# Bias folds moved into the second attention, and wider rings in the expert tiles

### Which function is being tuned?

```python
def _moe_mlp(xn, gate_w, w1, b1, w2, b2):
    T = xn.shape[0]
    logits = xn @ gate_w
    top_logits, top_idx = jax.lax.top_k(logits, TOP_K)          # TOP_K = 2
    top_gates = jax.nn.softmax(top_logits, axis=-1)
    gates = jnp.zeros((T, EXPERTS), xn.dtype).at[jnp.arange(T)[:, None], top_idx].set(top_gates)
    h = jax.nn.gelu(jnp.einsum('td,edh->teh', xn, w1) + b1, approximate=False)   # 192 -> 768
    y = jnp.einsum('teh,ehd->ted', h, w2) + b2                                   # 768 -> 192
    return jnp.einsum('ted,te->td', y, gates)
```

### What was edited?

The eight folds run in turns 5 to 12 of the second attention, one in each turn; for that w1 of experts 5, 6 and 7 is loaded first into staging buffers, which are then loaded again with other experts. Their results are added to b1 in one operation at the end of the second attention. In the expert stage the rings of gelu's output, h_hi and h_lo have six chunks instead of three, the up-projection has four banks instead of three, and the transposed rows have one bank instead of two. The h_hi copy moves from VectorE to ScalarE. The order of each engine's turn is new: all six down-projections of a tile lie in one turn, one turn later than most did, and GpSimd takes a tile's targets ahead of the scatter.

```diff
@@ second attention, VectorE and TensorE
             dve.wait_ge(running_ready, n_seq)
+            dve.wait_ge(mix.folded, N_EXP)
+            nc.vector.tensor_tensor(mix.b1[:], bank_e[:, 2 * P:2 * P + N_EXP * HC], mix.b1_raw[:], ALU.add)
...
+            def fold(t, u):
+
+                if isinstance(t, int) and FOLD_AT <= t < FOLD_AT + N_EXP:
+                    wait(pe, x1_ready, t)
+                    mix.fold(nc, pe, bank_e, given.norm2, t - FOLD_AT)
...
                 run(transpose_prob, 1, 0, 0)
+                run(fold, 2)
                 run(transpose_o, 2)
                 run(project, 0, 1)
 
-            pipeline(pe, n_seq, turn, AHEAD + 2, 4)
+            pipeline(pe, n_seq, turn, AHEAD + 6, 4)
             pe.wait_ge(x1_ready, n_seq)
             table.spread(nc, pe, bank_st[0][:, 0, :], prob[0][:, 0, 0:2, :], ident)
-            for e in range(mix.FOLDED):
-                mix.fold(nc, pe, bank_e, given.norm2, e)
@@ class Mixture
+    FOLDS = tuple(range(STAGES, N_EXP)) + tuple(range(AHEAD, STAGES)) + tuple(range(AHEAD))
...
+    def load_all(self, eng, A):
+
+        for e in range(self.STAGES, N_EXP):
+            self.load_first(eng, A, e)
+        for e in range(self.AHEAD, self.STAGES):
+            self.load(eng, A, e)
+        for e in range(self.AHEAD):
+            eng.wait_ge(self.folded, e + 1)
+            self.load(eng, A, e)
@@ experts
-    DEPTH = 3
+    DEPTH = 4
...
-    hf = ring("hf", [P, TILE], F32, DEPTH)
-    h_hi = ring("h_hi", [P, TILE], F16, DEPTH)
-    h_lo = ring("h_lo", [P, TILE], F16, DEPTH)
+    hf = ring("hf", [P, TILE], F32, HC)
+    h_hi = ring("h_hi", [P, TILE], F16, HC)
+    h_lo = ring("h_lo", [P, TILE], F16, HC)
...
-    bank_x, bank_h, bank_y, bank_t = psum[0:2], psum[2:2 + DEPTH], psum[5:7], psum[7]
+    bank_x, bank_h, bank_y = psum[0], psum[1:1 + DEPTH], psum[5:7]
@@ experts, GpSimd
-                run(scatter, 3)
                 run(targets, 0)
+                run(scatter, 2)
@@ experts, ScalarE
+            def h_high(j, u, c):
+                k = j * HC + c
+                act.wait_ge(gelu_ready, k + 1)
+                wait(act, chunk_used, k - HC + 1)
+                nc.scalar.copy(h_hi[c][:], hf[c][:]).then_inc(h_hi_ready, 1)
...
-                run(gelu, 2, 3)
-                run(gelu, 2, 4)
-                run(take_x, 0)
                 run(gelu, 2, 5)
+                run(h_high, 2, 0)
+                run(h_high, 2, 1)
+                run(h_high, 2, 2)
                 run(gelu, 1, 0)
                 run(gelu, 1, 1)
+                run(h_high, 2, 3)
+                run(take_x, 0)
                 run(gelu, 1, 2)
+                run(h_high, 2, 4)
+                run(gelu, 1, 3)
+                run(h_high, 2, 5)
+                run(gelu, 1, 4)
@@ experts, VectorE
-                run(add_bias, -4)
-                run(load_expert, 1)
+                run(load_expert, 3)
+                run(h_low, 2, 0)
                 run(gates_of, 0)
-                run(h_high, 1, 3)
-                run(h_low, 1, 3)
...
+                run(h_low, 2, 1)
+                run(h_low, 2, 2)
+                run(h_low, 2, 3)
+                run(add_b2, 3)
+                run(h_low, 2, 4)
+                run(gate_y, 3)
+                run(h_low, 2, 5)
@@ experts, TensorE
             def turn(run):
-                run(fold, -3)
                 run(recall_expert, 3)
                 run(recall_expert, 2)
                 run(load_expert, 1)
-                run(up, 2, 2)
-                run(down, 3, 5)
-                run(up, 2, 3)
-                run(up, 2, 4)
-                run(down, 2, 0)
-                run(down, 2, 1)
-                run(up, 2, 5)
-                run(transpose_x, 0)
-                run(down, 2, 2)
-                run(down, 2, 3)
-                run(up, 1, 0)
-                run(up, 1, 1)
-                run(down, 2, 4)
+                run(down, 3, 0)
+                run(up, 2, 4)
+                run(up, 2, 5)
+                run(down, 3, 1)
+                run(down, 3, 2)
+                run(up, 1, 0)
+                run(down, 3, 3)
+                run(up, 1, 1)
+                run(up, 1, 2)
+                run(transpose_x, 0)
+                run(down, 3, 4)
+                run(down, 3, 5)
+                run(up, 1, 3)
```

More of the change, by code:

```diff
@@ L149, in phases @@
         with ExitStack() as ctx:
-            experts(nc, A, ident, ident16, half_pow, given.norm2, psum, route, mix, table, out, lambda n, s, d: sb(n, s, d, ctx), sem)
+            experts(nc, A, ident, ident16, half_pow, psum, route, mix, table, out, lambda n, s, d: sb(n, s, d, ctx), sem)
 def first_attention(nc, A, h_all, ident, ident16, ones_rows, neg_low, half_pow, pairs, given, route, sb, sem, n_seq):
@@ L948, in second_attention @@
     AHEAD = 3
+    FOLD_AT = 3
     def hi_lo(u):
@@ L961, in _ @@
             mix.load_consts(nc, sp, A, route.tiles)
-            for e in range(mix.STAGES):
-                mix.load(sp, A, e)
+            mix.load_all(sp, A)
             sp.wait_ge(tokens_ready, 2)
@@ L972, in _ @@
                 sp.wait_ge(mix.lo_ready, 3 * e + 3)
-                sp.wait_ge(mix.folded, e + 1)
+                sp.wait_ge(mix.folded, N_EXP)
                 mix.load(sp, A, mix.STAGES + e)
@@ L1565 @@
     EARLY = 2
-    FOLDED = 3
+    AHEAD = N_EXP - STAGES
+    FOLDS = tuple(range(STAGES, N_EXP)) + tuple(range(AHEAD, STAGES)) + tuple(range(AHEAD))
     def __init__(self, h_all, sb, sem):
@@ L1590, in __init__, with loads, load_first @@
         self.total_set = sem("mix_total_set")
+    def loads(self, e):
+        u = e % self.STAGES
+        return 48 * (u < self.AHEAD) + 64 * (e // self.STAGES + 1)
+    def load_first(self, eng, A, e):
+        u = e % self.STAGES
+        load_split(eng, self.raw_loaded[u], self.raw1[u], A["L0_ffn_w1"][e], HID)
     def load(self, eng, A, e):
         u = e % self.STAGES
-        load_split(eng, self.raw_loaded[u], self.raw1[u], A["L0_ffn_w1"][e], HID)
+        self.load_first(eng, A, e)
         eng.dma_start(self.raw2[u][:], A["L0_ffn_w2"][e].rearrange("(c p) d -> p c d", p=P)).then_inc(self.raw_loaded[u], 16)
+    def load_all(self, eng, A):
+        for e in range(self.STAGES, N_EXP):
+            self.load_first(eng, A, e)
+        for e in range(self.AHEAD, self.STAGES):
[3 more added lines that the diff above has]
+            self.load(eng, A, e)
     def load_consts(self, nc, eng, A, tiles):
@@ L1609, in split_high @@
     def split_high(self, nc, act, e):
-        act.wait_ge(self.raw_loaded[e % self.STAGES], 64 * (e // self.STAGES) + 64)
+        act.wait_ge(self.raw_loaded[e % self.STAGES], self.loads(e))
         u, c = e % self.STAGES, slice(e * HID, (e + 1) * HID)
@@ L1626, in split_low, with fold @@
                                        ALU.mult, ALU.subtract).then_inc(self.lo_ready, 1)
-    def fold(self, nc, pe, bank, norm2, e):
+    def fold(self, nc, pe, bank, norm2, n):
+        e = self.FOLDS[n]
         u = e % self.STAGES
-        pe.wait_ge(self.raw_loaded[u], 64 * (e // self.STAGES) + 64)
+        pe.wait_ge(self.raw_loaded[u], 48 if e >= self.STAGES else self.loads(e))
         for c in range(HC):
@@ L1731, in spread, with experts @@
         last.then_inc(self.rows_filled, 1)
-def experts(nc, A, ident, ident16, half_pow, norm2, psum, route, mix, table, out, sb, sem):
+def experts(nc, A, ident, ident16, half_pow, psum, route, mix, table, out, sb, sem):
     NT = route.tiles
     A2 = TILE // P
-    DEPTH = 3
+    DEPTH = 4
     META = D
@@ L1753, in experts @@
     dest = ring("dest", [P, A2], I32, 4)
-    hf = ring("hf", [P, TILE], F32, DEPTH)
-    h_hi = ring("h_hi", [P, TILE], F16, DEPTH)
-    h_lo = ring("h_lo", [P, TILE], F16, DEPTH)
+    hf = ring("hf", [P, TILE], F32, HC)
+    h_hi = ring("h_hi", [P, TILE], F16, HC)
+    h_lo = ring("h_lo", [P, TILE], F16, HC)
     y_sum = sb("y_sum", [P, A2, D], F32)
     y_out = ring("y_out", [P, A2, D], F32)
-    bank_x, bank_h, bank_y, bank_t = psum[0:2], psum[2:2 + DEPTH], psum[5:7], psum[7]
-    b1_ready = sem("c_b1_ready")
+    bank_x, bank_h, bank_y = psum[0], psum[1:1 + DEPTH], psum[5:7]
     x_loaded = [sem(f"c_x_loaded{u}") for u in range(2)]
@@ L1816, in load_expert @@
                     sp.wait_ge(mix.lo_ready, 3 * (e - mix.STAGES) + 3)
-                    sp.wait_ge(mix.folded, e - mix.STAGES + 1)
                     mix.load(sp, A, e)
@@ L1865, in take_x @@
                 wait(act, h_filled, HC * (j - 1))
-                nc.scalar.copy(xt[u % 2][:].rearrange("p k t -> p (k t)"), bank_x[u % 2].bitcast(F16)[:, 0:3 * TILE]).then_inc(x_ready, 1)
+                nc.scalar.copy(xt[u % 2][:].rearrange("p k t -> p (k t)"), bank_x.bitcast(F16)[:, 0:3 * TILE]).then_inc(x_ready, 1)
+            def h_high(j, u, c):
[3 more added lines that the diff above has]
+                nc.scalar.copy(h_hi[c][:], hf[c][:]).then_inc(h_hi_ready, 1)
             def gelu(j, u, c):
@@ L1870, in gelu @@
```

(17 more changed lines are left out.)

### Where does the old version spend its time?

One profiled execution on the slowest core, in us unless ns is written; L12 is line 12 of the kernel. 1 busy time (PEld: TensorE's weight loads), 2 busy tenths in 40 slices (PEclk: granted clock), 3 DMA queues, 4 the chain that ended last, 5 costly groups with the idle time before them and its releaser, 6 DMA issues. The chain is left out here.

```text
span 2052.4 us, 75575 instructions
## 1 busy us (share of the span) xinstructions
PE 1808.2 (88%) x24428; PEld 1577.9 (77%) x24429; DVE 1587.9 (77%) x4570; ACT 1315.5 (64%) x3610; POOL 1040.1 (51%) x2080
## 2 busy tenths in 40 slices
PE   2999999999999995988888888867888888888894
PEld 2899999999999993777777777757777777777773
DVE  5788888888888875899999999973677777777773
ACT  2777777777777773888888888863444444444441
POOL 4444444445444421478777777871244434434442
PEclk8999999999999998999999999985799999999997
DMA  4101111110101006011110001114233333333335
GB/s 112 31 23 27 25 26 26 25 27 24 28 23 29 23 12 155 14 38 35 35 35 33 33 33 35 35 40 130 37 49 48 53 47 47 53 47 46 54 48 146
DMA packets 88862, 91.71 MB, mean 45 GB/s; under 512 B 20989, under 2 KB 80619, under 8 KB 88687
## 3 DMA queue, kind: packets, MB, share of 16 engines
q0 software_dynamic: 35808, 45.71, 12.4%
q1 hardware_dynamic: 52911, 41.85, 7.3%
q10 hardware_dynamic: 64, 3.15, 0.4%
HBM read 55.75 MB, written 41.20 MB: 47 GB/s over the span
## 5 line engine op out<-in xcount | busy, mean ns | idle before, releaser
L1841 POOL DMA_INDIRECT total<-y_out,dest x142 | 226.2, 1593 | 353.8 <-DVE y_out L1949 309.9
L1874 ACT ACTIVATE hf<-banks,b 128x256 f32<-128x256 f32 x426 | 201.7, 474 | 239.1 <-PE banks L1977 202.0
L1977 PE MATMUL banks<-c_xt,h_all 128*128 128x256 f16 x2130 | 286.0, 277 | 15.3 <-ACT hf L1874 12.1
L1977 PE MATMUL banks<-w_hi,h_hi 128*128 x852 | 212.3, 249 | 48.2 <-DVE h_lo L1924 48.2
L1977 PEld LDWEIGHTS banks<-c_xt,h_all 128*128 x2130 | 197.7, 99 | 60.1 <-issue 29.8
L404 ACT ACTIVATE prob<-banks,low 128x128 f32<-128x128 f32 x768 | 220.3, 382 | 36.0 <-DVE low L539 36.0
L1977 PE MATMUL banks<-w_hi,h_lo 128*128 x852 | 210.6, 247 | 0.0
L1977 PE MATMUL banks<-w_lo,h_hi 128*128 x852 | 210.4, 247 | 0.0
L1120 ACT ACTIVATE u_prob<-banks,u_low 128x128 f32<-128x128 f32 x768 | 205.7, 414 | 0.3 <-DVE u_low L1265 0.3
L1924 DVE TENSOR_TENSOR h_lo<-hf,h_hi 128x256 f16<-128x256 f32 x426 | 183.0, 429 | 14.7
L1920 DVE CAST h_hi<-hf 128x256 f16<-128x256 f32 x426 | 137.2, 322 | 63.9 <-ACT hf L1874 62.9
(11 more groups left out here) (327 smaller groups left out, 6796.9 us busy)
## 6 DMA issues: line engine op xcount, KB each, us to landing
x_rows<-x_queue SPq DMA_DIRECT2D x71, 196.0 KB, 2.6
total<-h_all SPq DMA_DIRECT2D x64, 96.0 KB, 1.6
raw_w<-in_L_ffn_w SPq DMA_DIRECT2D x8, 576.0 KB, 10.1
raw_w<-in_L_ffn_w SPq DMA_DIRECT2D x8, 384.0 KB, 9.5
raw_w<-in_L_ffn_w SPq DMA_DIRECT2D x16, 192.0 KB, 9.0
total<-y_out,dest POOLq DMA_INDIRECT x142, 3.6
x_queue<-u_rows,u_slot_now POOLq DMA_INDIRECT x128, 2.5
x_queue<-padding SPq DMA_DIRECT2D x8, 196.0 KB, 2.4
```

Of the source, the lines that this page charges most:

```text
L1841: nc.gpsimd.indirect_dma_start(out=route.total, out_offset=bass.IndirectOffsetOnAxis(ap=dest[u][:, a:a + 1].bitcast(U32), axis=0), in_=y_o ...
L1874: nc.scalar.activation(hf[c % DEPTH][:], bank_h[c % DEPTH][:, 0:TILE], ACT.Gelu, bias=mix.b1[:, bass.ds(expert[u] * HC + c, 1)], scale=1.0 ...
L1977: return nc.tensor.matmul(dst, lhsT, rhs, start=start, stop=stop, **k)
```

### How fast was the old version?

| | before |
|---|---|
| median of 3 runs | 2056.74 us (2052.93 to 2056.87) |
| the profiled execution | 2054.2 us, span 2052.4 us |
| TensorE busy | 1808.2 us, 88% of the span |
| VectorE busy | 1587.9 us, 77% |
| ScalarE busy | 1315.5 us, 64% |
| GpSimd busy | 1040.1 us, 51% |
| granted TensorE clock, mean | 0.962 of full speed |

### Faster or slower?

The kernel now needs 4.0% less time.

The changed kernel takes 1971.33 us (median of 4 runs, 1970.9 to 1980.14) against 2056.26 us before: a ratio of 0.9600, 95% interval 0.9572 to 0.9629. That is 85 us less; the profiled executions have spans of 1969.0 and 2052.4 us, 83.4 us apart.

The account below looks back on a forecast made before the run. TensorE, waiting for h_lo and gelu, was taken to set the expert stage's pace; 49 + 35 - 20 - 4 = 60 us saved gave 1996 us, range 1962 to 2036.

Parts of the forecast that it names:

- the size of the steady gain: Steady expert stage: waits for h_lo and gelu go, 8.0 to 7.25 us a tile, about 49 us saved over 65 tiles.
- The 35 us for taking the folds off the way into the expert stage: Between attention and first tiles: removing the folds, 25.4 and 25.8 us of TensorE, gives perhaps 35 us.
- The 20 us for the folds inside the second attention: Second attention: eight folds cost some 3.5 us each at full clock, little fits into gaps, about 20 us back.
- The 4 us for a longer end: End of the kernel: down-projections one turn later lengthen it by about 4 us.
- The feared way to the other side: Expert stage: ScalarE's fixed order with waits takes 8.3 us a tile, not 6.35; kernel 2070 us; chance of slower 0.10.
- The two terms of the folds together: Moving the folds: 35 us saved on the way into the expert stage, 20 us paid in the second attention.

### Why was the prediction right in direction and short by almost a third?

The main cause is the new order of the turn: each down-projection now uses chunks that gelu, h_hi and h_lo made a whole turn earlier. This took 1.36 us from each of 71 tiles (8.03 to 6.67 us). Moving only the down-projections one turn later, in the old order, took a tile from 8.14 to 7.04 us; the same old order with nothing but the wide rings and four banks stayed at 8.14 us, and that kernel took 2075 us. The 0.37 us that are left between 7.04 and 6.67 belong to the rest of the new sequence; which of its steps brings them is open. The six-chunk rings hold a tile's chunks for the turn that they wait; by themselves they bring nothing, and whether the new order would do with three was not run. With the copy of h_hi back on VectorE the kernel took 1975 us, and with three banks instead of four 1973 us: neither part matters for the time.

Point by point:

- The forecast of 1996 us (1962 to 2036) named the right bound, TensorE waiting for h_lo and gelu in the expert stage, and the right thing that would end it, chunks made a turn earlier. It set this down to the rings and the four banks; the fourth bank was not needed, and the rings did nothing without the order. The time came out at 1971 us, 85 us faster instead of 60.
- The step that failed is the size of the steady gain. It was put at 0.75 us a tile over 65 tiles, 49 us, because 7.1 us of "busy" time were taken for the least that TensorE needs. With the new tiles and the folds in their old places, the stretch from the matmuls that spread the tile table (just ahead of the first tile) to the last tile's transposes is 97.5 us shorter than before (610.2 to 512.7), so this term was worth twice as much. The busy time of before held waiting in it, as this timeline of TensorE in the old kernel shows (start, length, operation, [idle before, releaser]):

```profile
1702.26 0.50 PE L1993 MATMUL banks<-ident,x_rows 128*128 128x128 f16 x6
1702.59 0.25 PE L1977 MATMUL banks<-w_hi,h_hi 128*128 x1
...
1702.92 0.25 PE L1977 MATMUL banks<-w_lo,h_hi 128*128 x1
1703.01 0.25 PE L1977 MATMUL banks<-w_hi,h_lo 128*128 x1
1703.81 0.25 PE L1977 MATMUL banks<-w_hi,h_hi 128*128 x1 [0.56 <-DVE h_lo L1924]
1703.95 0.24 PE L1977 MATMUL banks<-w_lo,h_hi 128*128 x1
```

  A record is 0.25 us long, but in an unbroken run the next one starts 0.08 us after it. At the wait the starts lie 0.80 us apart: 0.72 us are lost, of which the profile calls 0.56 idle and the rest busy, the end of the last record. Such a wait hides some 0.17 us in this way, and a shorter gap, such as the 0.14 us from start to start behind it, is not listed as idle at all. Adding the distances of starts gives a better floor. In an unbroken stretch of the changed kernel

```profile
1701.22 1.25 PE L1988 MATMUL banks<-c_xt,h_all 128*128 128x256 f16 x10
1702.31 0.25 PE L1988 MATMUL banks<-w_hi,h_hi 128*128 x1
1702.39 0.25 PE L1988 MATMUL banks<-w_lo,h_hi 128*128 x1
...
1702.97 0.25 PE L1988 MATMUL banks<-w_hi,h_lo 128*128 x1
```

  ten up-projection matmuls take 1.09 us, a down-projection matmul 0.0825 us (0.66 us from 1702.31 to 1702.97 for eight), and six transposes 0.33 us (1702.26 to 1702.59 in the lines of before). A tile has 30, 36 and 6 of them: 3.27 + 2.97 + 0.33 = 6.57 us, against 6.67 measured. All these distances could be read in the trace of before. The Trainium skill, "TensorE: Matmul & The Clock Gate", section "Back-to-back issue gap", gives N / 2.4 + 2.5 ns between starts at full clock for a matmul taken by itself, and not for a stream with a weight load ahead of each matmul; that is an estimate of 109 and 82.5 ns for 256 and 192 columns. The trace agrees with 109 and 82.5 ns, although each matmul here has its own weight load. The section "Single matmul latency" of the same page of the Trainium skill has (398 + N) / 2.4 ns at full clock, which comes to 272.5 and 245.8 ns, and the records show 273 and 246; as the profile models the ends of matmuls, this agreement is no second measurement.
- The 35 us for taking the folds off the way into the expert stage were 25.8 us: the stretch from the tile table to the last transposes took 512.7 us with the new tiles and the folds in their old places, and 486.9 us with the folds moved. Part of that way is not TensorE's. The first tile's transposes start 27.2 us behind the tile table with the folds there and 19.1 us without them, only 8.1 us sooner, since TensorE then waits 17.9 us for the first tile's rows. Their load is issued 12.4 us behind the table, just behind the loads of two experts' weights, and takes 6.54 us to land, against some 2.6 us in the kernel before. That the weight loads are the reason was not tried. The other 17.7 us were gained behind the first tile's transposes.
- The 20 us for the folds inside the second attention were 36 us. The forecast priced the time TensorE spends on them at full clock and left out that the clock falls. The time at full clock was about right: the two fold turns that passed at a clock of 1.00 took 2.84 and 2.67 us longer than the same turns before, some 22 us for eight (an estimate). The other six, at 0.77 to 0.86, took 12.49 to 13.49 us instead of 11.28 and 11.40, so that the second attention grew by 31.9 us. The other 4 us lie ahead of its first result, a mark that moves by 6 us among the kernels that have the folds there.
- The 4 us for a longer end, which the forecast gives without a working, were 3.8 us.
- The feared way to the other side, ScalarE at 8.3 us a tile, did not come about: it is busy 79.02 of 100 us, 5.3 us a tile, with the h_hi copy at 399 ns beside gelu's 475, and in the steady stage TensorE waits for it no more. The forecast's own terms would have made that case some 2065 us and not 2070 (0.3 us more on each of 65 tiles, 20 and 4 us lost, 35 us gained).

The two terms of the folds together were forecast as a gain of 15 us and were a loss: with the folds left in their old places the new tiles take 1963.1 us against 1971.3. The steady term was too small by 48 us, and the two fold terms were too favourable by 9 and 16 us. That these errors partly cancel, so that the total was off by 25 us and not by 48, is luck.

### What carries over to other kernels?

When TensorE waits for a chain on other engines, ask first how far apart in program order the maker and the user of a chunk stand; here more buffers without a new order brought nothing. Take TensorE's floor from the distances between the starts of matmuls in an unbroken stretch, not from its busy time, which counts the end of the last record before each wait. Work that is moved into a stage where TensorE is at 87% is not hidden there: a fold of 3.6 us at full clock made its turn some 2.75 us longer, and what happened to the clock behind most folds came on top.

### What did the runs show of the hardware?

The granted clock fell although TensorE was never idle. In the changed kernel a fold, 24 records of fp32 matmuls with one column each, ran from 905.8 to 909.4 us, and another from 894.5 to 898.1 us; the stretches around them (length, busy PE, granted clock, DMA share, GB/s):

```profile
894.00:896.00 2.00, 2.00 (x16) 1.00 0.41 129
896.00:898.00 2.00, 2.00 (x14) 1.00 0.03 8
898.00:900.00 2.00, 1.79 (x26) 1.00 0.19 64
...
906.00:908.00 2.00, 2.00 (x15) 1.00 0.00 0
908.00:910.00 2.00, 2.00 (x18) 0.98 0.03 9
910.00:912.00 2.00, 2.00 (x20) 0.50 0.27 91
912.00:914.00 2.00, 2.00 (x34) 0.67 0.17 53
914.00:916.00 2.00, 2.00 (x35) 1.00 0.00 0
```

The later fold itself ran at 2.4 GHz; from 0.6 us behind it the projections ran at 1.2 GHz, with starts 0.105 us apart instead of 0.055. Behind the earlier fold the clock stayed at 1.00; what decides between the two was not found. A profile that shows TensorE busy without a gap can thus still hold a fall of the clock, which the column of the granted clock shows. Between the profiled executions of five kernels the same folds met a mean clock over 120 us from 0.89 down to 0.78, and the second attention's length differs by 10 us. The changed kernel's own four runs lie 9 us apart; their mean clocks, 0.957, 0.962, 0.963 and 0.959 in the order of the runs, do not follow their times (1970.9, 1971.46, 1971.2 and 1980.14 us), so that the clock makes up this spread is not shown. In the transition of the kernel before, twenty microseconds of little but such folds, with TensorE busy 18.30 us of them, passed at 0.50 throughout; the clock had stood at 0.50 in the 20 us ahead of them too.
